# A two-layer graph network whose wide gathers read the first layer's result further behind, with the prologue cut in pieces and the last sums behind the block's end

### Which function is being tuned?

```python
W   = einsum('rb,bio->rio', w_comp, weight)
msg = einsum('ni,rio->rno', x, W)[edge_type_16, src]
x1  = layernorm(x + segment_sum(msg, dst) + h_bias)
deg = maximum(segment_sum(ones, dst), 1)
x2  = layernorm(x1 @ W_self + b_self + (segment_sum(x1[src], dst) / deg) @ W_neigh)
```

### What was edited?

1. `READABLE` goes from 9 to 14 half-groups. It enters `readable`, `front`, the number of late edges that the build expects, and a threshold table that VectorE computes.
2. Five VectorE operations over 13 tiles in the prologue are each issued as five operations over three tiles (the last over one).
3. In the main loop TensorE turns a part between the two halves of a group instead of behind the first early half, and VectorE finishes a part ahead of the next one-hot work instead of at the loop's end.
4. The last sums, the closing quads' means, products, norms and stores are issued behind the end of the block, which no longer drains GpSimd.

```diff
-READABLE = 9
+READABLE = 14
...
+                tile_ranges = [(t0, min(t0 + 3, etiles)) for t0 in range(0, etiles, 3)]
...
-                nc.vector.tensor_tensor(apart, apart, flat, ALU.mult).then_inc(s_order, 1)
+                for t0, t1 in tile_ranges:
+                    last = nc.vector.tensor_tensor(apart[:, t0:t1], apart[:, t0:t1], flat[:, t0:t1], ALU.mult)
+                last.then_inc(s_order, 1)
...
-            with nc.Block() as block:
+            in_the_end = {}
+            with nc.Block(no_gpsimd_drain=True) as block:
...
-                    for k in range(all_quads):
+                    for k in range(closing[0]):
...
+                    def store_closing():
+                        for k in closing:
+                            store_out(k)
+                        for k in (last_quad - 1, last_quad):
+                            sp.wait_ge(stored2[k % 2], 16 * (k // 2 + 1) + (16 if k == last_quad else 0))
+                    in_the_end["sync"] = store_closing
...
                         if groups <= g < groups + 2:
                             add_sums(g - 2)
+                        if g in out_at:
+                            part_done(out_at[g])
                         if g % HALF == 1 and g // HALF + 1 < 2 * bodies:
                             relations_onehot(g // HALF + 1)
...
-                        if g in out_at:
-                            part_done(out_at[g])
...
+                    def finish_closing():
+                        add_late(late_groups - 2)
+                        add_late(late_groups - 1)
+                        stage_means(closing[1])
+                        stage_means(closing[2])
+                        for k in closing:
+                            quad_out(k)
+                    in_the_end["vector"] = finish_closing
...
-                        sum_group(g)
+                        sum_half(g, 0)
+                        early_half(g, 0)
                         if g in turned_at:
                             turn_part(turned_at[g])
+                        sum_half(g, 1)
                         early_half(g, 1)
...
+                    def multiply_closing():
+                        late_sums_of(late_groups - 1)
+                        for k in closing:
+                            mean_products(k)
+                    in_the_end["tensor"] = multiply_closing
...
+            in_the_end["tensor"]()
+            in_the_end["vector"]()
+            in_the_end["scalar"]()
+            in_the_end["sync"]()
```

More of the change, by code:

```diff
@@ L680, in _ @@
                 dve.wait_ge(s_duov, 2)
-                nc.vector.tensor_tensor(work2, work1, duo_lo[:, :].unsqueeze(2).to_broadcast([P, etiles, P]),
-                                        ALU.subtract).then_inc(s_relf, 1)
+                for t0, t1 in tile_ranges:
+                    last = nc.vector.tensor_tensor(work2[:, t0:t1], work1[:, t0:t1],
+                                                   duo_lo[:, t0:t1].unsqueeze(2).to_broadcast([P, t1 - t0, P]), ALU.subtract)
+                last.then_inc(s_relf, 1)
                 dve.wait_ge(s_srcf, 1)
-                nc.vector.tensor_tensor(apart, work0, thr[:, 0:etiles].unsqueeze(2).to_broadcast([P, etiles, P]),
-                                        ALU.is_ge).then_inc(s_dl, 1)
+                for t0, t1 in tile_ranges:
+                    last = nc.vector.tensor_tensor(apart[:, t0:t1], work0[:, t0:t1],
+                                                   thr[:, t0:t1].unsqueeze(2).to_broadcast([P, t1 - t0, P]), ALU.is_ge)
+                last.then_inc(s_dl, 1)
                 nc.vector.scalar_tensor_tensor(out=xt[:, 0, :], in0=work1[:, etiles - 1, :], scalar=float(n_nodes),
@@ L690, in _ @@
                 nc.vector.tensor_reduce(hi[:, 0:etiles - 1], work1[:, 0:etiles - 1, :], AX, ALU.max).then_inc(s_dl, 1)
-                nc.vector.tensor_tensor(flat[:, :, 0:P - 1], work1[:, :, 1:P], work1[:, :, 0:P - 1],
-                                        ALU.subtract).then_inc(s_order, 1)
+                for t0, t1 in tile_ranges:
+                    last = nc.vector.tensor_tensor(flat[:, t0:t1, 0:P - 1], work1[:, t0:t1, 1:P], work1[:, t0:t1, 0:P - 1],
+                                                   ALU.subtract)
+                last.then_inc(s_order, 1)
                 dve.wait_ge(s_next, 1)
@@ L717, in _ @@
                 dve.wait_ge(s_tot, 2)
-                nc.vector.tensor_tensor(apart, work0, work1, ALU.not_equal).then_inc(s_dl, 1)
+                for t0, t1 in tile_ranges:
+                    last = nc.vector.tensor_tensor(apart[:, t0:t1], work0[:, t0:t1], work1[:, t0:t1], ALU.not_equal)
+                last.then_inc(s_dl, 1)
                 nc.vector.tensor_tensor(expected[:, :], hi, due[:, :], ALU.subtract).then_inc(s_dl, 1)
@@ L1578, in _ @@
                             load_closing()
-                    for k in (last_quad - 1, last_quad):
-                        sp.wait_ge(stored2[k % 2], 16 * (k // 2 + 1) + (16 if k == last_quad else 0))
+                    def store_closing():
[4 more added lines that the diff above has]
+                    in_the_end["sync"] = store_closing
                 @block.gpsimd
@@ L1710, in _, with normalise_closing @@
                             keep_x1t(early)
-                    for k in closing:
-                        roots_of(n2, k)
-                        normalise_quad(n2, k)
+                    def normalise_closing():
+                        for k in closing:
+                            roots_of(n2, k)
+                            normalise_quad(n2, k)
+                    in_the_end["scalar"] = normalise_closing
                 @block.vector
@@ L2115, in _ @@
                     late_onehot(0)
-                    for j in range(late_groups + 4):
+                    for j in range(late_groups):
                         if j + 1 < late_groups:
@@ L2130, in _ @@
                             unpack_last(units - 1)
-                        if 2 <= j < late_groups + 2:
+                        if j >= 2:
                             add_late(j - 2)
@@ L2140, in _ @@
                             add_own(added_early[j], j - 1)
[L2141 to L2145, removed]
+                    def finish_closing():
[5 more added lines that the diff above has]
+                            quad_out(k)
+                    assert last_turn + 4 < late_groups and not any(ks for at in (means_at, outs_at) for j, ks in at.items() if j >= late_groups)
+                    in_the_end["vector"] = finish_closing
                 @block.tensor
@@ L2363, in quad_products @@
                         last.then_inc(n2.product, 1)
-                    for j in range(late_groups + 4):
+                    for j in range(late_groups - 1):
                         if j == 0:
@@ L2375, in _ @@
                             turn_x1_quad(k)
-                        if j < late_groups:
-                            late_sums_of(j)
+                        late_sums_of(j)
                         for k in products_at.get(j, ()):
@@ L2383, in _ @@
                             own_products(multiplied_early[j])
[L2384 to L2387, removed]
+                    def multiply_closing():
+                        late_sums_of(late_groups - 1)
+                        for k in closing:
+                            mean_products(k)
+                    assert not any(ks for at in (turns_x1_at, products_at) for j, ks in at.items() if j >= late_groups - 1)
+                    in_the_end["tensor"] = multiply_closing
[3 more added lines that the diff above has]
+            in_the_end["sync"]()
             scopes.pop().close()
```

### Where does the old version spend its time?

The page is one execution under the profiler, slowest core; times in us unless marked ns, Lnnn a source line. Parts: engine busy times, 40 slices in busy tenths (PEclk is TensorE's granted clock), DMA queues, the critical chain, the costliest instruction groups (busy, mean ns, idle before and its releaser), DMA issues.

```text
span 3195.4 us, 35857 instructions
## 1 busy us (share of the span) xinstructions
PE 2162.6 (68%) x12425; PEld 2082.6 (65%) x12425; DVE 1417.2 (44%) x3665; ACT 332.8 (10%) x668; POOL 2401.9 (75%) x2529
## 2 busy tenths in 40 slices
PE   2468878887878878778787878765555555555544
PEld 2457777777878777778787878754444444444444
DVE  6343333333333333333333333335577676767545
ACT  2111111111111111111111111100000000000011
POOL 7777777777777777777777777777777777777775
PEclk9777777777676777777777676755555556565566
DMA  3944444344444443444444444321222222222232
GB/s 109 319 123 116 121 122 121 114 121 122 121 124 120 120 123 117 121 122 121 122 118 120 121 122 119 112 86 53 63 73 63 62 63 69 66 69 77 76 95 73
DMA packets 257074, 343.46 MB, mean 107 GB/s; under 512 B 47088, under 2 KB 190037, under 8 KB 256886
## 3 DMA queue, kind: packets, MB, share of 16 engines
q0 software_dynamic: 104048, 261.39, 28.5%
q1 hardware_dynamic: 152838, 79.71, 8.5%
HBM read 309.37 MB, written 44.38 MB: 111 GB/s over the span
## 4 chain that ended last, share of the span: by engine, by line
POOL 69%; issue 23%; SPq 3%; PE 2%; DVE 1%; DMA 0%; ACT 0%; DVEq 0%; POOLq 0%; ACTq 0%
POOL rows L1609 44%; POOL rows L1636 25%; SPq L1460 1%; SPq L1463 1%; SPq L1442 1%; PE zps L2193 1%; POOL rows L1620 0%; PE tps L2228 0%; PE yps L2228 0%; DMA rows<-x_rows,picked_mem 0%; ACT acc L1679 0%; DMA x_x_rows<-zrow 0%; DVE acc L1844 0%; PE zps L2326 0%; SPq L1462 0%
## 5 line engine op out<-in xcount | busy, mean ns | idle before, releaser
L1609 POOL DMA_INDIRECT rows<-x_x_rows,src_t x1469 | 1398.8, 952 | 447.9 <-issue 447.6
L2193 PE MATMUL zps<-acc,rows 128*128 128x168 f32 x3322 | 721.5, 374 | 365.1 <-DMA rows<-x_x_rows,src_t 360.2
L2193 PEld LDWEIGHTS zps<-acc,rows 128*128 128x128 f32 x3322 | 618.5, 235 | 383.9 <-DMA rows<-x_x_rows,src_t 221.0
L1636 POOL DMA_INDIRECT rows<-x_rows,picked_mem x664 | 630.0, 949 | 202.5 <-issue 202.2
L2326 PE MATMUL zps<-acc,rows 128*128 128x128 f32 x1328 | 307.5, 405 | 392.4 <-DMA rows<-x_rows,picked_mem 380.6
L2326 PEld LDWEIGHTS zps<-acc,rows 128*128 128x128 f32 x1328 | 265.3, 297 | 426.3 <-DMA rows<-x_rows,picked_mem 264.4
L1844 DVE TENSOR_TENSOR acc<-acc,yps 128x63 f32 (+1 forms) x563 | 123.2, 219 | 838.7 <-PE yps L2228 747.5
L1822 DVE TENSOR_TENSOR acc<-oh,tps 128x1344 f32<-128x1344 f32 x208 | 323.3, 1554 | 29.3 <-PE tps L2180 1.8
L2207 PEld LDWEIGHTS yps<-oh,rows 128*128 128x128 f32 x1994 | 329.5, 243 | 0.0
L2207 PE MATMUL yps<-oh,rows 128*128 128x21 f32 x1994 | 310.6, 296 | 0.0
L2228 PE MATMUL yps<-acc,picked_mem 128*128 128x168 f32 x1120 | 296.0, 448 | 9.7 <-ACT acc L1679 9.7
(11 more groups left out here) (315 smaller groups left out, 1879.5 us busy)
## 6 DMA issues: line engine op xcount, KB each, us to landing
rows<-x_x_rows,src_t POOLq DMA_INDIRECT x1469, 2.8
acc<-in_edge_type_dram SPq DMA_DIRECT2D x207, 64.0 KB
x_x_rows<-in_x_dram SPq DMA_DIRECT2D x20, 576.0 KB
x_x_rows<-zrow SPq DMA_DIRECT2D x20, 576.0 KB
rows<-x_rows,picked_mem POOLq DMA_INDIRECT x664, 2.5
x_rows<-xout SPq DMA_DIRECT2D x49, 128.0 KB
xin<-in_x_dram SPq DMA_DIRECT2D x48, 128.0 KB, 2.3
out_dram<-xout SPq DMA_DIRECT2D x24, 256.0 KB
```

The costliest lines, as they stand in the source:

```text
L1609: gather = pool.indirect_dma_start(out=wide_rows[:, g % WIDE_SLOTS, c, :], out_offset=None, in_=table, in_offset=bass.IndirectOffsetOnAxis ...
L1636: pool.indirect_dma_start(out=rows[:, j % SLOTS, c, :], out_offset=None, in_=x1_rows[0:n_nodes, :], in_offset=bass.IndirectOffsetOnAxis(ap ...
L2193: last = nc.tensor.matmul(zwins[g % 2][:, c // HALF, c % HALF // 2], slot_rows(g, c), a[:, g % 4, c], start=(c % 2 == 0), stop=(c % 2 == 1 ...
```

### How fast was the old version?

| | |
|---|---|
| time, median of 3 runs | 3198.32 us (3196.71 to 3199.16) |
| the profiled execution's own time | 3197.31 us |
| its span | 3195.4 us |
| GpSimd busy | 2401.9 us (75%) |
| TensorE matmul busy | 2162.6 us (68%) |
| VectorE busy | 1417.2 us (44%) |
| ScalarE busy | 332.8 us (10%) |
| chain that ended last: POOL, issue | 69%, 23% |

### Did it help?

Change in run time: +0.43%.

| | before | after |
|---|---|---|
| time, median of 8 runs each, taken together | 3197.99 us | 3212.20 us |
| lowest to highest | 3195.98 to 3200.40 | 3210.32 to 3213.22 |
| the profiled execution's own time | 3197.31 us | 3205.74 us |
| its span | 3195.4 us | 3204.0 us |

The ratio is 1.0043, with a 95% interval of 1.0032 to 1.0054: the change costs 14.2 us. The kernel after is slower by 0.4%.

A forecast was written before the change was run, and what follows sets the result against it. GpSimd's gather queue was taken to bound the kernel, at 1.257 us a gather. From 3198.3 us, +19.4 for late gathers, -3 for the prologue and -2 for the end gave 3212.7; 3212.5 was predicted, between 3206 and 3218 us.

The forecast's parts named there:

- The bound: Main loop: GpSimd's gather queue sets the time at 1.257 us a gather and waits for nobody by more than 0.3 us.
- The size of that term: Late gathers: 1974 more late edges, 15.4 columns of 128, make 664 gathers 679 or 680, at 1.25 us each: +19.4 us.
- The prologue: Start of the kernel: gathers stretched by whole-array VectorE operations add about 5.6 us; pieces give back about half, -3 us.
- the silent step: Prologue to end: the -3 us entered the sum whole, with no later wait of GpSimd set against it.
- The end: Behind the last store's issue: moving the block's end ahead saves 2 of the 6.4 us to the span's end.
- The order of turning and finishing: Main loop, TensorE and VectorE: reordering the parts lies off GpSimd's path and gives nothing.
- The sum: Whole kernel: 3198.3 + 19.4 - 3 - 2 = 3212.7 us, with 3212.5 us named as the prediction.
- The forecast of the other side: Whole kernel: wide-gather stretch (10 us), prologue's 5.6 and end's 6.4 all go: 3196 us; chances 0.07 within 0.2%, 0.03 faster.

### Why was the prediction right?

**The bound: confirmed.** It was said that GpSimd's gather queue bounds the kernel, that it waits for nobody, and that a gather costs 1.25 us with its issue (the waits are judged below, at the prologue and the order). With `READABLE` raised from 9 to 14 and nothing else, the kernel made 15 more late gathers (679 for 664) and took 17.8 us more (ratio 1.0054, 1.0037 to 1.0071); with it put back to 9 in the changed kernel, the time went from 14.2 us above the kernel before to 3.5 us below, 17.7 us. The main cause of the slowdown is these 15 gathers, which the build adds since it counts on fewer parts of x1 being readable. Nothing was won for them, since GpSimd had no wait that a larger lag could take away.

**The size of that term: +19.4 us was forecast, 17.7 to 17.8 was measured.** The count was worked out as 15.4 columns and came out as 15, which is 18.8 us by the pitch; the rest lies inside the interval of the lag alone, +11.8 to +22.7 us.

**The prologue: -3 us was forecast, and the silent step that this gain lasts to the end failed.** Cutting five VectorE operations over 13 tiles into pieces does bring GpSimd forward: the 49th gather starts at 67.16 us in place of 70.76. The gathers that met such an operation had up to 2.63 us, and the one beside L737 has 1.12 now. But GpSimd does not keep clear of TensorE everywhere, and in the kernel after the gain is gone by the 145th gather, which starts at 191.56 us where it started at 191.23. Of the kernel after, the windows from 60 to 240 us (us, busy of PE, PEld, DVE, ACT and POOL, granted clock, DMA share, GB/s) show why:

```profile
60.00:120.00 60.00, 43.75 (x263) 41.53 (x264) 31.05 (x69) 12.23 (x21) 45.54 (x48) 0.80 0.90 263
120.00:180.00 60.00, 1.39 (x11) 1.11 (x9) 4.43 (x6) 0.19 (x2) 45.35 (x48) 0.54 1.02 304
180.00:240.00 60.00, 47.74 (x291) 45.21 (x292) 36.12 (x92) 13.77 (x29) 42.82 (x44) 0.89 0.28 79
```

From 120 to 180 us the DMA engines are full with laying the table, TensorE is busy for 1.4 us of 60, and GpSimd goes on with its 48 gathers, 45.35 us busy, into free slots of the row buffer. In the next 60 us it makes 44 only, where the kernel before made 48. The chain of waits of the kernel after, from 60 to 260 us (start us, us, what), names what let TensorE go on:

```profile
169.55 1.93 SPq L1474
171.52 5.50 DMA x_x_rows<-zrow
177.96 1.92 DMA deg_rows<-acc
180.98 4.86 PE tps L2255 x16
```

The last piece of the table, then a store of degrees behind it, then ScalarE, which waits for that store before it clears a part, then TensorE's products. The timeline of GpSimd there:

```profile
191.56 0.94 POOL L1623 DMA_INDIRECT rows<-in_x_dram,src_t  x1 [4.23 <-PE zps L2220]
```

A GpSimd that comes 3.6 us earlier reaches the end of its slots 3.6 us earlier and waits there for sums that TensorE can begin only behind the table. How much it loses depends on the margin, and that differs between executions. In the profile of the kernel before the sums that free the slots ended 7.0 us ahead of the gather that needs them, with the larger lag alone 3.7 us and with the moved end alone 1.9 us, for the store of degrees behind the table was issued at 174.1, 177.0 and 178.4 us. So the one profile that the prediction had showed more room than most. With the pieces alone the wait was 2.2 us, and the time fell by 2.3 us with an interval (-5.1 to +1.3) that holds both zero and the forecast; with pieces, end and order together it was 4.9 us at the longest, and the 400th gather started no earlier than without the pieces. That the end of the table laying sets this wait is read from the chain; no kernel was run with the laying changed.

**The end: -2 us was forecast, -4.2 was measured.** Here the mechanism was right and this term of the sum was sized too small. With only the last sums and closing quads issued behind the block's end, the kernel took 0.9987 of the time before (0.9978 to 0.9997). That interval reaches from -7.0 to -1.0 us; the profiles are sharper. From the last store's issue to the end of the span it was 2.0 us in all four kernels with the moved end and 6.4 to 6.6 in the four with the old one, a gain of about 4.5 us. The prediction took 2 of the 6.4 us and named no row that split them; the store itself needs no more than the 2.0 that are left.

**The order of turning and finishing: nothing was forecast, and the time shows nothing, but "off GpSimd's path" was not right.** Alone it gave a ratio of 1.0000 (0.999 to 1.001), and the changed kernel with the old order took 14.1 us more than before, against 14.2. Both have room for 2 us. In the traces the turn stands ahead of the second half of the sums and waits for ScalarE (1.62 us in the kernel after), and the sums free GpSimd's slots later: with the pieces in place, the 145th gather starts at 191.56 and 192.13 us with the new order and at 189.75 and 190.78 with the old one. So a part of what the pieces won was spent by the order. That it is TensorE's turn and not VectorE's earlier finishing is read from these rows; no kernel had one without the other.

**The sum** came within 0.5 us of the measured time (its terms add up to 3212.7, 3212.5 was named, 3212.2 was measured), closer than its terms deserve: by the medians the end gave 2.2 us more than was taken and the columns cost about 1.7 less, while the prologue's 3 us were for the most part not kept. That these errors cancel is luck. The last of them is a failed step: "that queue waits for nobody" holds for the profile from which it was read (but for 1.6 us on ScalarE at the very start), and was carried over to a kernel whose queue runs ahead. A queue that is ahead by slots has a margin, and a gain can be larger than what an execution leaves of it.

**The forecast of the other side**, 3196 us with the stretch of the wide gathers gone too, had no ground: the mean of a wide gather is 949 ns with the lag alone, with the pieces alone, with the end alone and with the order alone, so no part of the change sets it, and 2.0 of the 6.4 us at the end stay.

### What carries over to other kernels?

Where one queue sets the time, count its entries in the build: a constant that only says how far behind a consumer may read can change how many there are, and 15 entries at 1.25 us outweighed every saving beside them. Before a saving early in such a queue is put in the sum, look for the next place where the queue meets somebody else's buffer, for the gain is kept only up to the margin there. One profile gives one value of that margin; here it was 7.0, 3.7 and 1.9 us in three kernels with the same prologue and the same order. A reorder on another engine is free only while the queue does not wait for what it delays. A saving behind the queue's last entry, such as a block's end issued in the shadow of the last transfer, is kept whole: from the last gather to the end of the span it was 24.8 to 25.6 us in the four kernels with the old end and 20.4 to 21.2 in the four with the moved one.

### What did the runs show of the hardware?

A gather's issue on GpSimd is stretched by VectorE operations with two tensors from the on-chip memory as inputs, and not by reductions of the same length. Others stretch it too, by less or more: with the old lag in the changed kernel a gather beside a one-input operation over 1664 elements (1.04 us) took 1.18 us, and in the kernel after one beside a memset of 13 partitions and 1024 elements (0.91 us), and small operations behind it, took 1.75. In the kernel after, the gather at 23.12 us ran beside a reduction over 1664 elements:

```profile
22.20 1.88 DVE L703 TENSOR_REDUCE lates<-acc 128x13 f32<-128x1664 f32 x1
```
```profile
23.12 0.95 POOL L559 DMA_INDIRECT rows<-in_x_dram,idx  x1 [0.30 <-issue]
```

and took 0.95 us, the usual time, while the one beside the undivided two-input operation of 1.88 us took 2.63. In five pieces that operation takes 2.16 us in place of 1.88, and the gather 1.12. The Trainium skill says of this, in "SBUF — State Buffer", section "SBUF: two separate sides", that such a VectorE operation and a GpSimd operation that reads the same memory share a pair of ports as "an **exclusive lock**", held for the whole instruction. By that rule, one piece of about 0.43 us holds a gather up for no longer than that. The trace of the kernel after agrees: beside pieces alone its slowest gather took 1.30 us, 0.35 above the usual. But the bound is for one piece only: in the changed kernel with the old lag a gather beside several pieces took 1.79 us, 0.84 above the usual.

The pace of the gathers differs between profiles by more than most changes of this size would show: the 2000 gathers from the 400th on took 2511.3 us in the profile of before and 2504.6 to 2507.8 in the seven others. The kernel before was timed at 3198 us in the first comparison and at 3191 us in the two later ones. Whether the chip is the reason is not shown.
